# Routing steps on VectorE spread between the maxima of scores, routing matmuls at later places, expert rows queued behind their own tile's weights

**Profiler page.** The page is one execution under the profiler, slowest core; times in us unless marked ns, Lnnn a source line. Parts: engine busy times, 40 slices in busy tenths (PEclk is TensorE's granted clock), DMA queues, the critical chain, the costliest instruction groups (busy, mean ns, idle before and its releaser), DMA issues. The chain is left out here.

```text
span 1801.2 us, 25292 instructions
## 1 busy us (share of the span) xinstructions
PE 1366.3 (76%) x8343; PEld 602.9 (33%) x8375; DVE 1031.3 (57%) x1896; ACT 788.7 (44%) x1531; POOL 809.0 (45%) x902
## 2 busy tenths in 40 slices
PE   3588878888745881399998989989899988249981
PEld 1234333343324770022222222222222222138881
DVE  4467667766621225268787867778786664312223
ACT  1266555555522331056565545545454544014430
POOL 4133333333321440037665747576765656414441
PEclk9999788888867995579999989999999999569996
DMA  2343344321005642221312131211222111147775
GB/s 68 101 145 112 118 133 128 110 79 44 8 13 135 196 128 74 52 54 29 87 36 60 35 77 38 63 51 49 55 60 53 28 31 32 34 122 206 212 194 152
DMA packets 146868, 153.17 MB, mean 85 GB/s; under 512 B 23458, under 2 KB 118114, under 8 KB 143683
## 3 DMA queue, kind: packets, MB, share of 16 engines
q1 hardware_dynamic: 117058, 107.39, 23.4%
q10 hardware_dynamic: 22592, 29.69, 4.7%
q0 software_dynamic: 7104, 14.66, 2.5%
HBM read 97.65 MB, written 53.25 MB: 84 GB/s over the span
## 5 line engine op out<-in xcount | busy, mean ns | idle before, releaser
L1163 DVE TENSOR_REDUCE A_neg_max<-A_work 128x2 f32<-128x1024 f32 x256 | 308.7, 1218 | 163.5 <-PE A_work L1362 162.9
L1101 POOL TENSOR_TENSOR A_prob_sums<-A_probs 128x1024 f32<-128x1024 f32 x128 | 304.2, 2377 | 190.6 <-ACT A_probs L1269 190.5
L1269 ACT ACTIVATE A_probs<-A_scores 128x512 f32<-128x512 f32 x512 | 277.5, 595 | 203.5 <-PE A_scores L1351 198.1
L1376 PE MATMUL A_o<-A_probs,A_v 128*64 128x512 f32 x1024 | 288.5, 643 | 0.9 <-ACT A_ctxT L1276 0.9
L623 ACT ACTIVATE A_probs<-A_scores 128x512 f32<-128x512 f32 (+1 forms) x384 | 179.7, 521 | 123.0 <-PE A_scores L719 122.7
L1662 POOL DMA_INDIRECT results<-F_ys,F_xs x126 | 121.8, 967 | 207.2 <-DVE F_ys L1640 188.0
L1617 ACT ACTIVATE F_hT<-F_hp,F_w 128x256 f32<-128x256 f32 x252 | 105.3, 470 | 218.0 <-PE F_hp L1585 216.7
L1362 PE MATMUL A_work<-k_stack,q_stack 48*128 48x512 bf16 x512 | 105.8, 402 | 54.3 <-DMA k_stack<-qk_scratch 33.5
L540 DVE TENSOR_REDUCE A_neg_max<-A_work 128x8 f32<-128x1024 f32 x64 | 78.4, 1224 | 91.4 <-PE A_work L737 91.4
L1585 PE MATMUL F_hp<-F_xsT,F_w 128*128 128x256 f32 x504 | 126.6, 397 | 0.2
L1634 DVE TENSOR_TENSOR F_y_biased<-F_yp,F_b 128x256 f32<-128x256 f32 x63 | 26.8, 425 | 169.2 <-PE F_yp L1595 169.2
(11 more groups left out here) (218 smaller groups left out, 2102.6 us busy)
## 6 DMA issues: line engine op xcount, KB each, us to landing
x_slots<-zero ACTq DMA_DIRECT2D x40, 520.0 KB, 3.6
A_recip<-A_recips SPq DMA_DIRECT2D x64, 256.0 KB, 4.1
F_w<-in_L_ffn_w SPq DMA_DIRECT2D x63, 258.0 KB
F_w<-in_L_ffn_w SPq DMA_DIRECT2D x63, 256.0 KB
qk_scratch<-A_qk_parts SPq DMA_DIRECT2D x64, 192.0 KB, 3.0
F_xs<-x_slots SPq DMA_DIRECT2D x63, 130.0 KB
q_stack<-qk_scratch SPq DMA_DIRECT2D x32, 192.0 KB
k_stack<-qk_scratch SPq DMA_DIRECT2D x32, 192.0 KB
```

Of the source, the lines that this page charges most:

```text
L1101: pool.tensor_tensor(PS[:, s % 3, c], PT[:, n % RING], PT[:, n % RING + 1], ALU.add)\
L1163: dve.tensor_reduce(M[:, g % 2, v, 2 * i:2 * i + 2], WORK[:, m % 2], AX.X, ALU.max, negate=True).then_inc(w_free, 1)
L1269: act.activation(PT[:, n % RING, half, :], S[:, half, :], ACT.Exp, scale=scale).then_inc(exp_done, 1)
L1376: i = pe.matmul(O[DV * half:DV * half + DV, :], V[:, kt, at:at + DV], PT[:, n % RING, half, :], start=(kt == 0), stop=(kt == TT - 1))
```

**Old kernel.**

| what | value |
|---|---|
| median of 3 runs | 1785.11 us (1783.74 to 1803.29) |
| profiled execution | 1802.94 us, its span 1801.2 us |
| TensorE busy | 1366.3 us (76%) |
| VectorE busy | 1031.3 us (57%) |
| GpSimd busy | 809.0 us (45%) |
| ScalarE busy | 788.7 us (44%) |
| granted TensorE clock, whole span | 0.874 |
| expert weights, per tile | 258.0 KB and 256.0 KB |
| expert rows, per tile | 130.0 KB |

**Computes.**

```python
x = L0_attn_x                                            # (8, 512, 128)
x = x + attention0(layernorm(x))                         # 16 heads, causal, softmax
x = x + experts0(layernorm(x))                           # top 1 of 8, capacity 768, gelu
x = x + attention1(layernorm(x))                         # 16 heads, values of width 64
x = x + experts1(layernorm(x))                           # top 2 of 8, softmax of the two, relu
...
logits = x_flat @ router_w.T
chosen_e = jnp.argmax(probs, axis=-1)
pos = cumsum(onehot) at chosen_e, minus 1                # place in the expert's list
```

**Modification.** The helper that recorded one routing step and waited for it is split in two: `after` waits for the step before, `step` records. All routing functions of VectorE (`norm_dve`, `choose_dve`, `slots_dve`, `tiles_dve`, `statistics`) become generators that yield after each instruction (`statistics` after every second `bn_stats`); `begin` finishes the work in hand and starts the next, and `go_on(2)` runs two more steps at each (p, v). The jobs `RX`, `RL` and `RK`, the norm, the root, the weighing and the scatters get other places. In the expert stage's start the rows of a tile are queued behind the weights of that tile, where they stood behind the weights of all six.

```diff
-    def step(self, dve, instruction):
+    def after(self, dve):
+        if self.n:
+            dve.wait_ge(self.st, self.n)
+
+    def step(self, instruction):
         instruction.then_inc(self.st, 1)
         self.n += 1
-        dve.wait_ge(self.st, self.n)
...
-        self.step(dve, dve.tensor_tensor(N1, R0, R0, ALU.mult))
...
+        self.after(dve)
+        self.step(dve.tensor_tensor(N1, R0, R0, ALU.mult))
+        yield
...
+                trickle = [iter(())]
+
+                def go_on(n):
+                    for _ in range(n):
+                        next(trickle[0], None)
+
+                def begin(work):
+                    for _ in trickle[0]:
+                        pass
+                    trickle[0] = work
+                    go_on(1)
...
# attention0
-           (5, 1, "RX", -1), (5, 2, "OT1", 0), (6, 0, "RL", -1),
-           (6, 1, "MT0", 1), (7, 0, "RK", -1), (7, 2, "OT2", 0)]
-    TIMES = range(-2, B + 1)
+           (5, 2, "OT1", 0), (7, 0, "RX", -1), (7, 1, "RL", -1),
+           (6, 1, "MT0", 1), (7, 2, "OT2", 0), (3, 0, "RK", -2)]
+    TIMES = range(-2, B + 2)
...
-                        if p == 7 and 0 <= time - 1 < B:
-                            R.scatter_pool(pool, time - 1, 0)
+                        if p == 5 and 0 <= time - 2 < B:
+                            R.scatter_pool(pool, time - 2, 0)
...
-                            if (p, v) == (4, 2) and 0 <= time - 1 < B:
-                                R.norm_dve(dve, time - 1)
+                            go_on(2)
+                            if (p, v) == (4, 1) and 0 <= time - 1 < B:
+                                begin(statistics(time - 1))
+                            if (p, v) == (5, 2) and 0 <= time - 1 < B:
+                                begin(R.norm_dve(dve, time - 1))
...
# attention1
-           (7, 0, "RX", -1), (0, 0, "RL", -2), (1, 2, "RK", -2)]
+           (0, 0, "RX", -2), (0, 1, "RL", -2), (3, 0, "RK", -2)]
...
-                        if p in (2, 3) and 0 <= time - 2 < B:
-                            R.scatter_pool(pool, time - 2, p - 2)
+                        if p in (5, 6) and 0 <= time - 2 < B:
+                            R.scatter_pool(pool, time - 2, p - 5)
...
-                                statistics(time - 1)
-                            if (p, v) == (5, 2) and 0 <= time - 1 < B:
-                                R.norm_dve(dve, time - 1)
+                                begin(statistics(time - 1))
+                            if (p, v) == (7, 0) and 0 <= time - 1 < B:
+                                begin(R.norm_dve(dve, time - 1))
+                            go_on(2)
...
# moe
                     for j in range(DEPTH):
                         weights(j, j)
-                    for j in range(DEPTH):
                         rows(j, j)
```

More of the change, by code:

```diff
@@ L121, in norm_dve @@
         dve.wait_ge(self.root, 2 * b + 2)
-        self.step(dve, dve.tensor_tensor(N1, R0, R0, ALU.mult))
-        self.step(dve, dve.scalar_tensor_tensor(N1, self.MV[:, of, 1], EPS, N1, ALU.add, ALU.mult))
-        self.step(dve, dve.tensor_scalar(N1, N1, -0.5, 1.5, ALU.mult, ALU.add))
-        self.step(dve, dve.tensor_tensor(self.RSTD[:, of], R0, N1, ALU.mult))
+        self.after(dve)
+        self.step(dve.tensor_tensor(N1, R0, R0, ALU.mult))
+        yield
+        self.after(dve)
+        self.step(dve.scalar_tensor_tensor(N1, self.MV[:, of, 1], EPS, N1, ALU.add, ALU.mult))
+        yield
+        self.after(dve)
+        self.step(dve.tensor_scalar(N1, N1, -0.5, 1.5, ALU.mult, ALU.add))
+        yield
+        self.after(dve)
+        self.step(dve.tensor_tensor(self.RSTD[:, of], R0, N1, ALU.mult))
+        yield
+        self.after(dve)
         if b >= 1:
@@ new lines, in choose_dve @@
+            self.step(dve.tensor_reduce(self.TOPV[:, j, :], src, AX.X, ALU.max))
+            yield
+            self.after(dve)
+            self.step(dve.tensor_tensor(TM1, src, self.over_e(self.TOPV[:, j, :]), ALU.is_equal))
+            yield
+            self.after(dve)
+            self.step(dve.tensor_tensor(TM1, TM1, self.over_t(W8), ALU.mult))
+            yield
+            self.after(dve)
+            self.step(dve.tensor_reduce(self.PICK[:, j, :], TM1, AX.X, ALU.max))
+            yield
@@ L176, in choose_dve @@
+            self.after(dve)
+            self.step(dve.tensor_tensor(self.OH[:, j], self.over_t(W8), self.over_e(self.PICK[:, j, :]),
+                                        ALU.is_equal))
+            yield
             if j + 1 < self.TOP:
-                self.step(dve, dve.scalar_tensor_tensor(TM2, self.OH[:, j], -3e38, LG, ALU.mult, ALU.add))
+                self.after(dve)
+                self.step(dve.scalar_tensor_tensor(TM2, self.OH[:, j], -3e38, LG, ALU.mult, ALU.add))
+                yield
@@ L178, in choose_dve @@
                 src = TM2
         if self.layer == 0:
-            self.step(dve, dve.tensor_tensor(TM1, LG, self.over_e(self.TOPV[:, 0, :]), ALU.subtract))
-            self.step(dve, dve.tensor_copy(self.OHB[:, :, :], self.OH[:, 0]))
-        else:
-            self.step(dve, dve.tensor_tensor(self.EXPD[:, :], self.TOPV[:, 1, :], self.TOPV[:, 0, :], ALU.subtract))
-            self.step(dve, dve.tensor_tensor(self.OHB[:, :, :], self.OH[:, 0], self.OH[:, 1], ALU.add))
-        self.step(dve, dve.tensor_reduce(self.SUM[:, :], self.OHB[:, :, :].rearrange("p t e -> p e t"), AX.X, ALU.add))
+            self.after(dve)
@@ new lines, in choose_dve @@
+            self.step(dve.tensor_tensor(TM1, LG, self.over_e(self.TOPV[:, 0, :]), ALU.subtract))
+            yield
+            self.after(dve)
+            self.step(dve.tensor_copy(self.OHB[:, :, :], self.OH[:, 0]))
+            yield
+        else:
+            self.after(dve)
+            self.step(dve.tensor_tensor(self.EXPD[:, :], self.TOPV[:, 1, :], self.TOPV[:, 0, :], ALU.subtract))
+            yield
+            self.after(dve)
+            self.step(dve.tensor_tensor(self.OHB[:, :, :], self.OH[:, 0], self.OH[:, 1], ALU.add))
+            yield
@@ L186, in choose_dve @@
+        self.after(dve)
+        self.step(dve.tensor_reduce(self.SUM[:, :], self.OHB[:, :, :].rearrange("p t e -> p e t"), AX.X, ALU.add))
+        yield
+        self.after(dve)
         dve.tensor_tensor(self.CUM[:, b + 1, :], self.CUM[:, b, :], self.SUM[:, :], ALU.add).then_inc(self.chosen, 1)
@@ L215, in slots_dve @@
             G = self.GATE[:, 0, :]
+            self.after(dve)
             dve.tensor_tensor(TM1, ranks, self.OH[:, 0], ALU.mult).then_inc(aux_free, 1)
-            self.step(dve, dve.tensor_reduce(G, TM2, AX.X, ALU.add))
+            yield
+            self.step(dve.tensor_reduce(G, TM2, AX.X, ALU.add))
+            yield
             dve.wait_ge(aux_free, k + 1)
-            self.step(dve, dve.tensor_reduce(RANK, TM1, AX.X, ALU.add))
-            self.step(dve, dve.reciprocal(G, G))
-            self.step(dve, dve.tensor_scalar(KEEP, RANK, CAP - 0.5, None, ALU.is_lt))
@@ new lines, in slots_dve @@
+            self.step(dve.tensor_reduce(RANK, TM1, AX.X, ALU.add))
+            yield
+            self.after(dve)
+            self.step(dve.reciprocal(G, G))
+            yield
+            self.after(dve)
+            self.step(dve.tensor_scalar(KEEP, RANK, CAP - 0.5, None, ALU.is_lt))
+            yield
+            self.after(dve)
+            self.step(dve.tensor_tensor(G, G, KEEP, ALU.mult))
+            yield
+            self.after(dve)
+            self.step(dve.tensor_scalar(self.PICK[:, 0, :], self.PICK[:, 0, :], -float(self.CAPX),
+                                        float(E * self.CAPX), ALU.mult, ALU.add))
@@ L228, in slots_dve @@
+            yield
+            self.after(dve)
+            self.step(dve.tensor_tensor(RANK, RANK, self.PICK[:, 0, :], ALU.add))
+            yield
+            self.after(dve)
+            self.step(dve.tensor_tensor(RANK, RANK, self.SPILL[:, of], ALU.subtract))
+            yield
+            self.after(dve)
+            self.step(dve.tensor_tensor(RANK, RANK, KEEP, ALU.mult))
+            yield
+            self.after(dve)
             dve.tensor_tensor(self.SLOT[:, 0, of], RANK, self.SPILL[:, of], ALU.add).then_inc(self.slotted, 1)
@@ L229, in slots_dve @@
         else:
-            self.step(dve, dve.tensor_tensor(TM1, ranks, self.OH[:, 0], ALU.mult))
-            last = dve.tensor_tensor(TM2, ranks, self.OH[:, 1], ALU.mult)
+            self.after(dve)
+            self.step(dve.tensor_tensor(TM1, ranks, self.OH[:, 0], ALU.mult))
             if b == B - 1:
-                self.step(dve, last)
-                last = dve.tensor_copy(self.SUM[:, :], AX1[:, TT * E:TT * E + E])
-            last.then_inc(aux_free, 1)
-            dve.wait_ge(aux_free, k + 1)
@@ L237, in slots_dve @@
[L237 to L246, removed]
@@ L247, in slots_dve @@
-            last.then_inc(self.slotted, 1)
+                dve.wait_ge(self.chosen, B)
```

(113 more changed lines are left out.)

**Effect.** Run time went up by 3.4%.

The changed kernel took 1852.34 us (median of 4 runs, 1843.14 to 1853.28) against 1787.26 us for the kernel before (the three runs of above and a fourth): 1.0335 times the time before, 95% interval 1.0274 to 1.0395. The profiled execution took 1843.14 us, the fastest of the four, and the one of before, 1802.94 us, was near that kernel's slowest; their spans differ by 40 us where the medians differ by 65. The traces therefore say where the time went, and the ratios how much it was.

What follows compares the result with a forecast made beforehand. TensorE was taken to set the pace of both attentions, so the change could give only TensorE's waits there; with the experts, 18 + 10 + 6 + 20 - 5 = 49 us off 1785 gave 1736 us, range 1705 to 1776.

Steps and rivals of the forecast that it cites:

- The norm's new wait for the scatter: Both layers: VectorE stands still before writing the one rows tile until the scatter has read it; mostly hidden, costs 5 us.
- the strongest way to end slower: VectorE's wait for the scatter not hidden: some 5 us in each of 15 sequences, 75 us added, about 1811 us.
- the wait for split maxima: Layer 0, TensorE: 18.1 us stay, as GpSimd's scatter moves from ahead of one split to ahead of another.
- waits for normed rows: Taken as layer 0, TensorE: 13.0 us shrink by perhaps 6, since the rows job moves more than a pair later.
- waits for maxima: Layer 1, TensorE waiting for VectorE: 20.5 us halve with routing in pieces of two steps, 10 us gone.
- The wait for the normalised context: Layer 1, TensorE: 25.6 us lose 18 us, as GpSimd's scatters move from pairs 2 and 3 to 5 and 6.
- The experts gain 20 us: Expert stages: first rows wait behind one tile's weights, not six; of 2 x 15 us, 20 counted.
- all the gains together: The forecast's gains: normalised context 18, maxima 10, normed rows 6 and experts 20 us.

**Why the prediction was wrong.**

The forecast was 1736 us, in a range of 1705 to 1776; the kernel took 1852.34 us, 1.0335 times the time before. The main cause is where the change puts GpSimd's scatter and VectorE's norm against each other. The norm of a sequence writes the one tile of normed rows less than a pair of heads behind the scatter that must have read it, and VectorE stood still there for 77.7 us, 14 times, where the kernel before had no such wait. Holding that tile twice in the changed kernel, and changing nothing else, gave 1812.07 us, 1.0102 of the time before: 2.3 points, about 42 us, of the 4.3 points that the routing's part of the change cost. The same second tile in the kernel before gained nothing (0.9975, 0.9933 to 1.0017). Two other places account for more than the 2.0 points left: with the tile held twice, the scatter of layer 0 one pair later and the norm of layer 1 back at its old place, the kernel took 1756.48 us, 0.9808 of the time before. Of the 6.1 points between forecast and measurement the wait is 2.3, these two places are 2.9, and 0.8 are left.

- "The norm's new wait for the scatter is mostly hidden by the two buffers of raw scores: 5 us." This is the step that failed: the wait was worth about 42 us. In layer 1 one such wait (6.87 us), with a row instruction behind it that took 4.76 us instead of 0.34 beside GpSimd's long ones, held VectorE's next maxima back until 11.5 us after the norm could have gone on. The two buffers hid about half of that: TensorE stood still for 5.43 us, and behind it its granted clock was 0.50 (1.2 GHz), where it had been 1.00 (2.4 GHz). Behind the last score, with nothing left to hide it, TensorE waited 14.89 us for one sequence's rows. I had named this as the strongest way to end slower, as 5 us in each of 15 sequences, 75 us, with 1811 us as its end. The idle time of VectorE came near that, but otherwise than reckoned: 14 waits of up to 10.2 us, 77.7 in all (the 4.85 us that the 5 came from end with GpSimd's next job and not with the landing). Only some 42 of them were time of the kernel, and the end still lay above 1811 us, because two other places cost time that the sum had not counted.
- "In layer 0 the wait for split maxima stays, since the scatter only moves from ahead of one split to ahead of another." Wrong in size and in what it left open: the wait rose from 18.1 to 24.3 us. Layer 0 grew by 12.6 us: besides these 6.2, scores waited 15.2 us for the rows of maxima against 3.7, and the wait for normed rows there went from 3.5 to 10.0, while one for part of the maxima fell from 13.4 to 1.9. The doubled tile did not change layer 0's length (441.6 and 442.7 us). Putting the scatter one pair later, where no split follows at once, took 28.3 us off layer 0, and the wait for split maxima was gone. Since 18.1 us of it had stood in the trace before, part of this is a gain that only another place would bring, and not a loss made good.
- "In layer 0 TensorE's 13.0 us of waits for normed rows shrink by 6, as their job moves later." The 13.0 us were of both layers, only 3.5 of them among layer 0's scores, and the wait grew to 51.1 us, since the norm moved later as well and was drawn out in steps: among layer 0's scores to 10.0, among layer 1's to 12.6, and at the two ends behind the scores to 28.5. With the tile held twice it was still 41.3 us. Of these the 21.3 in layer 1 go with row instructions of 0.34 us that took up to 7.46 us beside GpSimd's; with the norm of layer 1 back at its old place they were gone, and layer 1 was 19.8 us shorter. The 10 us in layer 0 stayed. With the tile held twice and each routing job run at once, 9.5 us were left of the whole wait, but TensorE then waited 36.2 us for another job's sums to be read out.
- "Half of the 20.5 us of waits for maxima goes in layer 1, since routing runs in pieces of two steps: 10 us." It rose to 33.4 us, because VectorE's stillness reaches TensorE by this path. With the tile held twice it was 10.8 us, the number of the forecast, but not by its mechanism: with the tile held twice and each routing job run at once it was 11.5 us. The number was luck; which of the new places lowers the wait, no run separates. In time the spreading was worth nothing that the runs resolve: 1804.49 us with the jobs at once, 1812.07 with the steps spread, overlapping intervals.
- "The wait for the normalised context loses 18 us." It fell from 25.6 to 9.9 us, 15.7: right.
- "The experts gain 20 us." Right: TensorE's wait for expert rows fell from 91.2 to 73.4 us, and with this reordering alone the kernel took 1769.61 us, 0.9902 of the time before. The longest wait of each expert stage, 31.2 and 40.0 us, fell by 12.6 us, where 15 had been counted.

Not settled: whether the routing's moves gain anything once they are put right. The fastest kernel (0.9808, 0.973 to 0.9886) and the reordered expert rows alone (0.9902, 0.9863 to 0.9941) overlap in their intervals. The 15 to 16 us that scores wait for the rows of maxima in layer 0 stand in the kernels with the steps spread, also in the fastest, and not in those with each job at once (3.5 and 3.7 us); but layer 0 was no shorter there (446.5 and 445.1 us), and how the spreading delays those rows was not traced. The granted clock of layer 1 fell from 0.96 to 0.92 with TensorE's waits, with 14.2 us more busy time among the 29.0 us, and was 0.95 in the fastest kernel; no run changes the waits and keeps the clock, so what each of them costs by itself is open.

**What to carry to other kernels.**

Before moving work on a side engine, list for each of its outputs and inputs which buffer is held once, and count the distance to the next writer in the new order, not in the old: here a distance of more than half a sequence in layer 0, and of one and a half pairs of heads in layer 1, became less than a pair, at a cost of 42 us. A long job on GpSimd is priced by what stands directly behind it in GpSimd's own order, so it belongs ahead of something that nobody waits for; one pair of heads was worth 28 us in layer 0. When a wait named as the worst case costs more than all the gains together (75 us against 54 here), count its length in the trace instead of calling it hidden. And when a forecast number comes true, look whether its mechanism did: the halved wait for maxima stood there with and without the spreading that was to bring it.

**What the runs showed of the hardware that was not expected.**

A VectorE instruction can be held through a whole run of GpSimd instructions, not only through the one that is under way. With the tile held twice, the 128x128 row instruction, 0.34 us at the median, took 7.46 us: it started at 1042.06 during one GpSimd instruction and ended at 1049.52, 0.1 us after the fourth in a row; the first three of the same sequence, beside GpSimd's scatter DMAs, took 0.35 us and, two together, 0.60. In the changed kernel one took 4.76 us and ended 0.1 us after the last of three. The kernel before has the effect in small (0.53 us in the mean, 2.44 at worst), so its trace could have warned of the norm's new place. In the fastest kernel, with layer 1's norm back at its old place, the same instruction, beside GpSimd's scatter DMAs and no long GpSimd instruction, took 0.34 to 0.35 us.

The Trainium skill, page "SBUF — State Buffer", section "Who interferes with whom", says that VectorE's tensor_scalar can, in its two-port modes, take the port pair that it shares with GpSimd, and that whoever issues first has the pair for the whole instruction while the other is blocked. The trace agrees that VectorE's instruction is blocked, though no run here shows in which mode it ran. It differs in the length: the GpSimd instruction under way at 1042.06 ended at 1042.76, and the later ones, which started after VectorE's, still went ahead of it.
